# Output projection in rounded high and low parts, with four banks for turned rows and the stores on another queue

**Profile.** How to read it: one execution, slowest core, us unless ns; L and a number is a source line. 1 busy time by engine, 2 the same in 40 slices (tenths; PEclk the granted TensorE clock), 3 DMA queues, 4 the chain that set the end, 5 groups by cost and what they waited for, 6 DMA issues and landing times.

```text
span 385.2 us, 6790 instructions
## 1 busy us (share of the span) xinstructions
PE 326.1 (85%) x1637; PEld 251.3 (65%) x1638; DVE 256.6 (67%) x699; ACT 137.8 (36%) x254; POOL 121.4 (32%) x141
## 2 busy tenths in 40 slices
PE   2978998998898899869236999999999999359996
PEld 2646677676666688758234777777777777247775
DVE  2167568584858166487951788888888888547663
ACT  3446474375335524322240333333333333112221
POOL 4246135034015533166740133333333333400000
PEclk9998999998999689595655999999999999859999
DMA  5690030030004111256878233343433333077882
GB/s 164 202 292 1 0 111 0 2 105 6 1 0 124 41 55 19 92 168 224 276 213 240 90 106 124 119 131 106 145 118 125 105 119 105 0 272 217 255 265 82
DMA packets 30860, 46.43 MB, mean 121 GB/s; under 512 B 3563, under 2 KB 23415, under 8 KB 30840
## 3 DMA queue, kind: packets, MB, share of 16 engines
q1 hardware_dynamic: 24640, 32.09, 28.0%
q0 software_dynamic: 4656, 12.66, 8.6%
q10 hardware_dynamic: 1544, 1.45, 1.2%
HBM read 30.37 MB, written 17.65 MB: 125 GB/s over the span
## 4 chain that ended last, share of the span: by engine, by line
PE 59%; DVE 13%; DMA 13%; issue 6%; ACT 3%; SPq 3%; POOL 1%; ACTq 1%; DVEq 0%; POOLq 0%
PE ps L1490 27%; PE ps L1295 6%; PE ps L1325 5%; PE ps L1528 4%; DMA w_rows<-routed_g 3%; PE ps L1353 3%; PE ps L1309 3%; PE ps L1280 3%; PE ps L1480 2%; DMA bo_wide<-routed_x 2%; DMA x_all<-in_x 2%; PE ps L1252 2%; DVE row_max L830 2%; DVE xm L822 2%; DMA routed_x<-xm,place_id 2%
## 5 line engine op out<-in xcount | busy, mean ns | idle before, releaser
L1490 PE MATMUL ps<-w_parts,xs_hi 128*128 x312 | 100.0, 417 | 1.5 <-DVE xs_lo L1076 1.0
L1490 PEld LDWEIGHTS ps<-w_parts,xs_hi 128*128 128x128 f32 x312 | 54.8, 192 | 19.7 <-issue 12.1
L761 ACT ACTIVATE sig<-sig 128x512 f32<-128x512 f32 x39 | 24.7, 633 | 72.7 <-DVE sig L1096 72.7
L1490 PE MATMUL ps<-w_parts,xs_lo 128*128 x156 | 49.5, 399 | 0.0
L573 POOL DMA_INDIRECT routed_g<-qo_t,return_id x20 | 21.2, 1060 | 57.3 <-DVE return_id L1108 57.3
L1096 DVE TENSOR_TENSOR sig<-ps,w_rows 128x512 f32<-128x512 f32 x39 | 27.0, 692 | 15.5 <-issue 12.1
L1490 PEld LDWEIGHTS ps<-w_parts,xs_lo 128*128 128x128 f32 x156 | 29.9, 191 | 6.5
L830 DVE TENSOR_REDUCE row_max<-ps 128x8 f32<-128x512 f32 x32 | 21.9, 686 | 16.8 <-PE ps L1295 16.7
L519 POOL TENSOR_TENSOR w_parts<-work_lo,w_parts 128x512 fp32r<-128x512 f32 x16 | 21.0, 1314 | 36.7 <-ACT work_lo L646 36.7
L573 POOL DMA_INDIRECT routed_g<-k_blk,return_id x19 | 20.0, 1054 | 38.3 <-DVE return_id L1108 38.0
L1528 PE MATMUL ps<-fwo_t,sig 128*128 128x256 f32 x128 | 30.7, 385 | 0.0
(11 more groups left out here) (185 smaller groups left out, 595.0 us busy)
## 6 DMA issues: line engine op xcount, KB each, us to landing
w_rows<-in_L_ffn_W SPq DMA_DIRECT2D x8, 1024.0 KB, 5.9
w_rows<-routed_g SPq DMA_DIRECT2D x16, 512.0 KB, 4.3
bo_wide<-routed_x SPq DMA_DIRECT2D x20, 130.0 KB, 2.1
v_blk<-routed_x SPq DMA_DIRECT2D x19, 130.0 KB, 2.1
x_all<-in_x SPq DMA_DIRECT2D x4, 512.0 KB, 8.3
b_linear<-in_L_ffn_b SPq DMA_DIRECT2D x4, 512.0 KB, 5.2
w_rows<-in_L_ffn_b SPq DMA_DIRECT2D x1, 2048.0 KB, 9.8
out<-qo_t SPq DMA_DIRECT2D x16, 128.0 KB, 2.7
```

The source lines that it names most:

```text
L761: nc.scalar.activation(sig[:, s], sig[:, s], ACT.Sigmoid).then_inc(sig_ready, 1)
L1490: last = nc.tensor.matmul(bank, xpart[:, s, d], wpart[:, bass.ds(e, 1), d, w].rearrange("p o n -> p (o n)"), start=(k == 0 and d == 0), st ...
```

**Old kernel.**

| what | value |
|---|---|
| median of 3 runs (range) | 386.19 us (385.51 to 388.53) |
| profiled execution: its time, its span | 386.94 us, 385.2 us |
| busy share of the span: PE, DVE, ACT, POOL | 85%, 67%, 36%, 32% |
| L1528 projection, busy | 30.7 us (128 records, 385 ns each) |
| L1520 turning, busy | 11.1 us (64 records, 300 ns each) |
| L774 copy of turned rows, busy | 9.6 us (16, 597 ns each) |
| L1137, L1141 combining, busy | 7.8 us and 12.0 us (16 each) |
| L1153 finish, busy | 7.7 us (16, 483 ns each) |
| first transpose of the last stage starts | 341.30 us |

**Computes.**

```python
x = x + tanh(g_xattn[0]) * attention(layernorm(x), ctx_1024, ...)
# the mixture of experts, on h = layernorm(x):
for e in range(8):
    a, b = split(h @ W1[e].T + b1[e])          # 512 each
    g = a * sigmoid(b)
    out = out + (g @ Wo.T + bo) * comb[..., e]  # comb: two nonzero weights per token
x = x + tanh(g_ffn[0]) * out
```

**Change tried.** The weights and the turned rows are split into a rounded high part (fp32r, written by ScalarE) and the rest (written by GpSimd as a difference), in space that the first layer's weights held. The projection becomes three products of four matmuls: high x high, high x low, low x high. ScalarE copies each turned tile twice: to the high part and, unrounded, to `mix_t`, from which GpSimd subtracts. Turned rows get four PSUM banks, and TensorE turns tile t+2 before it projects tile t. Output stores are issued by ScalarE instead of SyncE.

```diff
--- before.py
+++ after.py
@@ -184,7 +184,11 @@
 
         tmp = x_t[:, 0, 0]
         mix = x_t[:, 1]
-        mix_t = sig[:].rearrange("p s (j t) -> p s j t", j=HJ)
+        mix_t = sig[:]
+
+        fwo_hi, fwo_lo = (w1_parts[:, 0, 0, n].rearrange("p (j d) -> p j d", j=HJ) for n in range(2))
+        mix_hi, mix_lo = (w1_parts[:, 1, n].rearrange("p m (q j t) -> p (m q) j t", q=2, j=HJ) for n in range(2))
+        TURNED_BANKS = (0, 1, 4, 5)
         out_rows = hidden[:, 0].rearrange("p (s d) -> p s d", s=2)
         stats = sb("stats", [P, CB, CT, 6])
         meanvar = sb("meanvar", [P, CB, CT, 2])
@@ -320,6 +324,10 @@
         bias_added = sem("bias_added")
         mix_turned = sem("mix_turned")
         mix_t_ready = sem("mix_t_ready")
+        mix_hi_ready = sem("mix_hi_ready")
+        mix_lo_ready = sem("mix_lo_ready")
+        fwo_hi_ready = sem("fwo_hi_ready")
+        fwo_lo_ready = sem("fwo_lo_ready")
         y_done = sem("y_done")
         y_ready = sem("y_ready")
         out_stored = [sem(f"out_stored{s}") for s in range(2)]
@@ -412,10 +420,6 @@
             sp.wait_ge(row_known, ROUTED - 2)
             load(ROUTED - 1, 0)
 
-            def store(t, s):
-                sp.wait_ge(y_ready, t + 1 + SLOTS2)
-                sp.dma_start(out_view[:, bass.ds(t, 1)].rearrange("p o d -> p (o d)"), out_rows[:, s]).then_inc(out_stored[s], 16)
-
             def fetch(t, q):
                 sp.dma_start(picked[q], returned_view[:, bass.ds(t, 1)].rearrange("p o k h -> p (o k) h")).then_inc(gathered[q], 16)
 
@@ -428,9 +432,6 @@
                 for q in range(SLOTS4):
                     sp.wait_ge(mix_ready, r * SLOTS4 + q + 1 + SLOTS4)
                     fetch(r * SLOTS4 + q + SLOTS4, q)
-                    store(r * SLOTS4 + q, q % 2)
-            for t in range(TILES - SLOTS4, TILES):
-                store(t, t % 2)
             for s in range(2):
                 sp.wait_ge(out_stored[s], 16 * (TILES // 2) + 16)
 
@@ -567,6 +568,8 @@
                     nc.gpsimd.memset(zeros[:, EXPERT_COL:ROW], 0.0).then_inc(zeros_ready, 1)
                     ramp(zeros[:, PAIR_COL:EXPERT_COL], [[0, 1]], base=NOWHERE, rows=0).then_inc(zeros_ready, 1)
 
+            pool.sem_inc(mix_lo_ready, SLOTS2)
+
             def give_back(i, q):
                 pool.wait_ge(hidden_ready, i + 1 + SLOTS2)
                 pool.wait_ge(id_ready, i + 1)
@@ -575,6 +578,19 @@
 
             for i in range(ROUTED):
                 give_back(i, i % SLOTS4)
+
+            pool.wait_ge(fwo_hi_ready, 1)
+            nc.gpsimd.tensor_tensor(fwo_lo, fwo_t[:], fwo_hi.bitcast(F32), ALU.subtract).then_inc(fwo_lo_ready, 1)
+
+            def low_mix(t, q):
+                pool.wait_ge(mix_t_ready, t + 1 + SLOTS2)
+                pool.wait_ge(mix_hi_ready, t + 1)
+                nc.gpsimd.tensor_tensor(mix_lo[:, q], mix_t[:, q % 2].rearrange("p (j t) -> p j t", j=HJ), mix_hi[:, q].bitcast(F32),
+                                        ALU.subtract).then_inc(mix_lo_ready, 1)
+
+            with pool.Fori(0, TILES // SLOTS4) as r:
+                for q in range(SLOTS4):
+                    low_mix(r * SLOTS4 + q, q)
 
         @block.scalar
         def _(act):
@@ -767,15 +783,32 @@
                     gate(r * 2 + s, s)
             gate(ROUTED - 1, 0)
 
-            def turned_mix(t, s):
+            act.wait_ge(a_done, ROUTED + SLOTS2)
+            nc.scalar.activation(fwo_hi, fwo_t[:], ACT.Copy).then_inc(fwo_hi_ready, 1)
+
+            def turned_mix(t, q):
                 act.wait_ge(mix_turned, t + 1)
 
                 act.wait_ge(y_done, t + 1)
-                nc.scalar.activation(mix_t[:, s], ps[:, s], ACT.Copy).then_inc(mix_t_ready, 1)
-
-            with act.Fori(0, TILES // 2) as r:
-                for s in range(2):
-                    turned_mix(r * 2 + s, s)
+                nc.scalar.activation(mix_hi[:, q], ps[:, TURNED_BANKS[q]], ACT.Copy).then_inc(mix_hi_ready, 1)
+
+                act.wait_ge(mix_lo_ready, t + 1)
+                nc.scalar.activation(mix_t[:, q % 2], ps[:, TURNED_BANKS[q]], ACT.Copy).then_inc(mix_t_ready, 1)
+
+            def store(t, s):
+                act.wait_ge(y_ready, t + 1 + SLOTS2)
+                act.dma_start(out_view[:, bass.ds(t, 1)].rearrange("p o d -> p (o d)"), out_rows[:, s]).then_inc(out_stored[s], 16)
+
+            for t in range(2):
+                turned_mix(t, t)
+            with act.Fori(0, TILES // SLOTS4 - 1) as r:
+                for q in range(SLOTS4):
+                    turned_mix(r * SLOTS4 + q + 2, (q + 2) % SLOTS4)
+                    store(r * SLOTS4 + q, q % 2)
+            for t in range(TILES - SLOTS4, TILES):
+                if t + 2 < TILES:
+                    turned_mix(t + 2, (t + 2) % SLOTS4)
+                store(t, t % 2)
 
         @block.vector
         def _(dve):
@@ -1147,7 +1180,7 @@
             def finish(t, s, stores):
 
                 xr = x_all[:, bass.ds(t, 1)].rearrange("p o d -> p (o d)")
-                dve.wait_ge(y_done, t + 1 + SLOTS2)
+                dve.wait_ge(y_done, t + 1 + SLOTS4)
 
                 dve.wait_ge(out_stored[s], stores * 16 + 16)
                 nc.vector.scalar_tensor_tensor(out_rows[:, s], ps[:, 2 + s, 0:D], tgain[:, 1:2], xr, ALU.mult, ALU.add).then_inc(y_ready, 1)
@@ -1167,7 +1200,7 @@
         def _(pe):
 
             pe.sem_inc(a_done, SLOTS2)
-            pe.sem_inc(y_done, SLOTS2)
+            pe.sem_inc(y_done, SLOTS4)
 
 
             pe.wait_ge(consts_ready, CONSTS)
@@ -1512,30 +1545,36 @@
                     hidden_units(r * 2 + s, s, (r * 2 + s + 1, 1 - s, r + s + 1))
             hidden_units(ROUTED - 1, 0, None)
 
-            def turn_mix(t, s):
+            def turn_mix(t, q):
                 pe.wait_ge(mix_ready, t + 1 + SLOTS4)
 
                 pe.wait_ge(mix_t_ready, t + 1)
                 for j in range(HJ):
-                    last = nc.tensor.transpose(ps[:, s, j * P:(j + 1) * P], mix[:, s, j * P:(j + 1) * P], ident[:])
+                    last = nc.tensor.transpose(ps[:, TURNED_BANKS[q], j * P:(j + 1) * P], mix[:, q % 2, j * P:(j + 1) * P], ident[:])
                 last.then_inc(mix_turned, 1)
 
-            def project(t, s):
-                pe.wait_ge(mix_t_ready, t + 1 + SLOTS2)
+            def project(t, q):
+                pe.wait_ge(mix_lo_ready, t + 1 + SLOTS2)
 
                 pe.wait_ge(y_ready, t + 1)
-                for j in range(HJ):
-                    last = nc.tensor.matmul(ps[:, 2 + s, 0:D], mix_t[:, s, j], fwo_t[:, j], start=(j == 0), stop=(j == HJ - 1))
+                parts = ((mix_hi, fwo_hi), (mix_hi, fwo_lo), (mix_lo, fwo_hi))
+                for k, (mpart, wpart) in enumerate(parts):
+                    for j in range(HJ):
+                        last = nc.tensor.matmul(ps[:, 2 + q % 2, 0:D], mpart[:, q, j], wpart[:, j],
+                                                start=(k == 0 and j == 0), stop=(k == len(parts) - 1 and j == HJ - 1))
                 last.then_inc(y_done, 1)
 
             turn_mix(0, 0)
-            with pe.Fori(0, TILES // 2 - 1) as r:
-                for s in range(2):
-                    turn_mix(r * 2 + s + 1, 1 - s)
-                    project(r * 2 + s, s)
-            turn_mix(TILES - 1, 1)
-            project(TILES - 2, 0)
-            project(TILES - 1, 1)
+            turn_mix(1, 1)
+            pe.wait_ge(fwo_lo_ready, 1)
+            with pe.Fori(0, TILES // SLOTS4 - 1) as r:
+                for q in range(SLOTS4):
+                    turn_mix(r * SLOTS4 + q + 2, (q + 2) % SLOTS4)
+                    project(r * SLOTS4 + q, q)
+            for t in range(TILES - SLOTS4, TILES):
+                if t + 2 < TILES:
+                    turn_mix(t + 2, (t + 2) % SLOTS4)
+                project(t, t % SLOTS4)
 
 
 # ---- launch: one core; inputs and outputs as the reference has them ----
```

**Predicted.** TensorE was taken to bound the last stage before, and one chain through TensorE and VectorE after: 13 periods +25.5 us, last projections about -0.5, third turning about +1, giving 411 us; range 403 to 427, slower 0.95.

**Outcome.** Slower: a run takes 10.3% more time than it did.

The changed kernel takes 427.83 us (median; 426.74 to 428.45 in four runs) against 387.36 us of the kernel before in the same comparison: a ratio of 1.1028, 95% interval 1.0936 to 1.112. Its profiled span is 426.5 us, against 385.2.

What follows compares the result with a forecast made beforehand.

Steps and rivals of the forecast that it cites:

- the order: Last stage: projection t, finish t, combine t+3, turning t+3, projection t+1 become one chain; 1.96 us more per period, +25.5 us.
- The period at the full clock: Last stage: one tile's period, 2.8 + 1.65 = 4.45 us, 1.96 us more than before, recurring 13 times.
- The two halves of the sum: Last-stage period: projection 1.65 us plus about 0.15 us handover; start of finish to start of next projection 2.66 us.
- the period that the forecast had read its parts from: Last stage of the kernel before: from the start of finish at 350.99 us to the projection at 353.65 us, 2.66 us.
- The step that failed: Last stage: TensorE busy about half the time, so part may run at 1.2 GHz; up to 16 us, only widening the range.
- the 16 us: Last stage: the most that running partly at 1.2 GHz would add, counted only in the upward range.
- its own example of such a stretch: Profile of the kernel before: a stretch with TensorE busy 2.64 of 5 us was granted a clock of 0.83.
- That GpSimd, the copies and the stores go beside the chain at no cost: Last stage: second copy, subtraction and output stores have two periods of slack; effect taken as nothing, though GpSimd may slow VectorE.
- the third turning: Start of the last stage: the first projection waits for one more tile to be turned, about +1 us.
- The last tiles: End of the last stage: the last three projections run freely, about -0.5 us.
- The strongest way to the other side: Last stage: if TensorE's queue did not hold turning t+3 behind projection t, shorter projections save 0.25 us a tile, 382 us.

**Why the forecast of 411 us had the mechanism right and the size wrong.**

**The main cause is the order, and the forecast named it.** TensorE turns tile t+2 before it projects tile t, while VectorE combines tile t+3 only after it has finished tile t. So each tile goes through projection, finish, combining and turning one after the other, before the next projection may start: 5.35 us a tile over the 13 tiles to which this applies, and 2.44 us in the kernel before. With turning put back to one tile ahead and everything else of the change kept, the kernel took 392.0 us instead of 427.83; with combining moved to three tiles ahead it took 390.68 us; in both a tile took 2.49 us. The order alone, put into the kernel before, made 433.02 us (one run) of 386 to 391.

**The period at the full clock was forecast as 4.45 us and measured as 4.44 us.** That was measured in the changed kernel with matmuls that nothing reads filling TensorE's waits, so that the clock stayed at 1.00 from 350 us on; 13 such periods cost 25.9 us more than before, where the forecast had 25.5. The two halves of the sum came near as well: from the start of a projection to its finish 1.85 us on average (forecast: 1.65 and 0.15 for handing over), from there to the start of the next projection 2.58 (forecast: 2.66). In the second half there is luck: the first combining instruction took 0.73 us on average and not 0.49, since GpSimd's subtraction ran at the same time, but in the period that the forecast had read its parts from, 0.65 us lay between the start of finish and that of this instruction, and here 0.44 on average.

**The step that failed is the clock.** The forecast put nothing for the lower clock into its sum, and let it only widen the range, by up to 16 us. In the changed kernel the granted clock was 0.50 from 350 to 360 us and between 0.50 and 0.84 in later stretches of 5 us up to 415 us; the period was 5.35 us and not 4.44, and 11.9 us of the loss came from that. TensorE's waiting, about 2 us in each period while VectorE ran its three instructions, went on at either level; where the waits were filled, the clock stayed up and the kernel took 415.86 us.

The 11.9 us are a net figure. Projection and turning took 15.2 us longer in the 13 periods than with the waits filled, and 3.3 us came back because at this pace the first combining instruction kept its 0.48 us. Nor did the 16 us come from a row: the two periods that lay wholly at 0.50, from 349.80 to 361.40 us, took 5.75 and 5.85 us, and 13 like them would have cost about 18 us over 4.44 (an estimate). This belonged in the central sum: the forecast had itself worked out that TensorE would be busy about half of the time, and its own example of such a stretch, 2.64 of 5 us busy, had a mean clock of 0.83. The Trainium skill, "TensorE: Matmul & The Clock Gate", section "What's actually happening", says that the throttled state is the default and that activity releases it; the traces agree, with 0.50 in most stretches of the chain with its waits and 1.00 with the waits filled.

**That GpSimd, the copies and the stores go beside the chain at no cost was too simple, and three smaller terms were left out or too small.** The start, from the first transpose to the first finish, got 3.2 us longer, where the forecast gave 1 for the third turning. That turning waits for the third tile to be combined: the first projection began 5.12 us after the first transpose, and 2.36 before. With the order alone, without GpSimd's work, it was 4.50 us, so most of this is the order; beside GpSimd's subtraction VectorE's second combining instruction took 1.57 us instead of 0.75. The end was put at nothing and cost 1.6 us: from the last finish to the end 4.23 us passed instead of 2.68, as GpSimd closed behind its last subtraction with a DRAIN of 7.09 us that ended at 426.3 us, 1.6 us after SyncE had seen the last store land. Inside the chain at the low clock the forecast held: VectorE's instructions had their old lengths (0.48 and 0.75 us), as GpSimd's work fell beside the projection. The last tiles gained 1.4 us, and the forecast gave 0.5.

**The sum.** The terms of the forecast add up to 412.2 us (386.2 + 25.5 - 0.5 + 1), not to 411. The loss was 41.3 us by the spans and 26.0 by these terms; of the 15.3 between them the clock makes 11.9, the start 2.2, the end 1.6, and the last tiles give 0.9 back; the rest is below 1 us.

**The strongest way to the other side did not occur.** It supposed that turning would not be held back behind the projection, and 382 us. Even with that undone, by turning one tile ahead or by combining three tiles ahead, the kernel came to 392.0 and 390.68 us and not below the kernel before, though twelve rounded matmuls are shorter than the f32 projection (1.43 against 1.73 us at the full clock, by the distance of the last finishes of the changed kernel and of the kernel before with the order alone). The period was 2.49 us in both, against 2.44 before. With turning one ahead the projections waited 4.9 us in all for GpSimd's subtraction; with combining three ahead the first combining instruction took 0.97 us on average next to it, and not 0.485. What either would give without GpSimd's subtraction was not tried.

**What to carry to other kernels.**

When one engine's lookahead is deepened by a tile, compare its order with that of the engine that feeds it: if the producer still makes tile t+3 only after it has consumed tile t, a deeper lookahead closes a loop and takes the overlap away. Deepen both or neither: here both engines one step deeper, or TensorE's step taken back, gave 2.49 us a tile, and TensorE's alone 5.35. And when such a loop leaves TensorE waiting in each period, put the lower clock into the central estimate, not only into the range: here TensorE waited about 2 us of each 5.35, and the lower clock made 12 of 40 us. Last, look at what the engine beside the chain does at the end: GpSimd's last subtraction was no step of the chain that needed to be fast, and its closing still ended last.

**What the runs showed of the hardware.**

- Adding 156 matmuls that nothing reads made the changed kernel 12 us faster (415.86 us against 427.83): without them the granted clock was 0.50 or 0.51 in 8 of the 14 stretches of 5 us from 350 to 420 us, with them 1.00 from 350 us on.
- Where they overlapped, instructions of VectorE and of GpSimd lengthened one another: a 128x512 tensor_scalar with a factor per partition went from 0.485 us to as much as 1.58 us, the two-input combining instruction from 0.75 to 1.57 us, and GpSimd's subtraction from 1.27 to 1.72 us. The finish, which reads one of its inputs from PSUM, stayed at 0.48 us in every kernel. The Trainium skill, "SBUF — State Buffer", section "Who interferes with whom", says that a VectorE instruction with two SBUF inputs contends with a GpSimd one that reads SBUF, and that one in a two-port mode contends with GpSimd too. The traces agree for the two-input combining instruction and for the finish, by these numbers; which mode the tensor_scalar ran in, no run shows.
- From the last finish to the end 4.2 to 4.4 us passed in the four kernels with GpSimd's subtractions, and 2.6 to 2.7 us in the two without. In all four GpSimd's closing DRAIN took 7.08 to 7.09 us from about the start of the last subtraction and ended 0.2 to 0.3 us before the span did. In the two without, it took 7.43 us and was over at 340.8 and 340.9 us, before the first transpose of the last stage. The four kernels also store on ScalarE's queue and the two on SyncE's, but in the four SyncE had seen the last store land 1.8 to 1.9 us before the end. So the traces point to the DRAIN and not to the queue; no run changed either by itself.
